# Four shifted tiles of the first chunk made on TensorE from the own rows, with layer 0's weights loaded in two halves behind them

### What is the reference?

```python
prev, direct = x, []
for w, b in ((w0, b0), (w1, b1), (w2, b2)):
    h = prev.shape[1]                       # 40, 64, 64
    wr = w.reshape(128, h, 40)
    out = relu(einsum('bhd,bmd,ohm->bod', prev, x, wr) + b[None, :, None])
    prev = out[:, :64]
    direct.append(out[:, 64:])
y = concatenate(direct, axis=1).sum(-1) @ wl.T
```

### What was edited?

Tiles 0 to 3 of chunk 0's shifted rows are no longer loaded. GpSimd makes `pick`, a matrix of zeros and ones (120 x 147), with a memset and two selects; a slice of it times `own` on TensorE gives a shifted tile in one of the four PSUM tiles that hold `prev0` and `prev1` later. VectorE multiplies each of these tiles with `own` by itself. Layer 0's weights come in two halves (4 and 3 tiles) on SyncE's queue right behind the own rows, and their sums are made in two steps. The first quarter of layer 1's weights moves from SyncE's queue to ScalarE's, where the layer 0 weights were, behind ScalarE's copy of the own rows.

```diff
+EXPANDED = 4
+HALVES0 = ((0, PAIR * 2), (PAIR * 2, T0))
...
+        pick = sb("pick", [P0, P0 + SPT * SPT * (EXPANDED - 1)])
...
+        expanded = prev0 + prev1
...
+        def is_expanded(q, k):
+            return q == 0 and pair(k)[1] <= EXPANDED
...
             def load_own(q):
                 if q >= 1:
                     sp.wait_ge(own_in_psum, q)
+                if q == 1:
+                    sp.wait_ge(z0_made, (EXPANDED + 1) // PAIR)
...
             load_own(0)
+            for i, (a, b) in enumerate(HALVES0):
+                sp.dma_start(w0_sb[:, a * O:b * O], w0a[:, a * O:b * O]).then_inc(w0_here[i], 16)
+                sp.dma_start(w0b_raw[:, a * O:b * O], w0b[:, a * O:b * O]).then_inc(w0_here[i], 16)
             for k in range(PAIRS):
-                load_shifted(0, k)
-            load_weights(sp, w1_raw, w1, O, w1_here[0][0], 0, 0)
+                if not is_expanded(0, k):
+                    load_shifted(0, k)
             load_fields(0, 0)
...
             def product0(q, k):
                 a, b = pair(k)
-                if k == 0:
-                    dve.wait_ge(own_in_psum, q + 1)
-                dve.wait_ge(shifted_here[k], 16 * len(ROWS0) * (q + 1))
+                if is_expanded(q, k):
+                    if k == 0:
+                        dve.wait_ge(own_here, 16 * len(ROWS0))
+                    for t in range(a, b):
+                        dve.wait_ge(expanded_made, t + 1)
+                        last = nc.vector.tensor_tensor(z0[:, t * CHUNK:(t + 1) * CHUNK], own[:, :],
+                                                       expanded[t % len(expanded)][0:P0, :], ALU.mult)
+                    last.then_inc(z0_made, 1)
+                    return
+                dve.wait_ge(own_in_psum, q + 1)
+                dve.wait_ge(shifted_here[k], 16 * len(ROWS0) * (q + int(not is_expanded(0, k))))
...
-            for k in range(PAIRS):
-                a, b = pair(k)
-                dve.wait_ge(w0_here[k], 32)
+            for i, (a, b) in enumerate(HALVES0):
+                product0(0, 2 * i)
+                dve.wait_ge(w0_here[i], 32)
                 nc.vector.tensor_tensor(w0_sb[:, a * O:b * O], w0_sb[:, a * O:b * O], w0b_raw[:, a * O:b * O],
                                         ALU.add).then_inc(w0_summed, 1)
-                product0(0, k)
+                product0(0, 2 * i + 1)
...
+            nc.gpsimd.memset(pick[:, :], 0.0).then_inc(pick_made, 1)
+            columns = pick.shape[1] // SPT
+            for wrap in range(2):
+                pool.wait_ge(pick_made, wrap + 1)
+                by_shift = pick[:, :].rearrange("p (m i) -> p i m", i=SPT)
+                nc.gpsimd.affine_select(by_shift, by_shift, [[-SPT, SPT], [-SPT, columns]], ALU.not_equal, 1.0,
+                                        base=P0 * wrap, channel_multiplier=1).then_inc(pick_made, 1)
...
-            load_w0(0)
             act.dma_start(bias_sb[:], bias).then_inc(small_here, 16)
             act.dma_start(wl_sb[:, 0:3], wl).then_inc(small_here, 16)
             own_to_psum(0)
-            load_w0(1)
-            load_w0(2)
-            load_w0(3)
+            load_weights(act, w1_raw, w1, O, w1_here[0][0], 0, 0)
...
                 if q == 0:
-                    pe.wait_ge(w0_summed, k + 1)
+                    pe.wait_ge(w0_summed, k // 2 + 1)
...
+            def expand(t):
+                if t == 0:
+                    pe.wait_ge(own_here, 16 * len(ROWS0))
+                    pe.wait_ge(pick_made, 3)
+                if t >= len(expanded):
+                    pe.wait_ge(z0_made, (t - len(expanded)) // PAIR + 1)
+                at = SPT * SPT * t
+                nc.tensor.matmul(expanded[t % len(expanded)][0:P0, :], pick[:, at:at + P0], own[:, :],
+                                 start=True, stop=True).then_inc(expanded_made, 1)
...
             for _ in range(WARM_UPS):
                 nc.tensor.matmul(acc0[:, :], direct01[:, 0:O], direct01[:, :], start=True, stop=True)
+            for t in range(min(EXPANDED, len(expanded))):
+                expand(t)
             for k in range(PAIRS):
                 sums0(0, k)
```

### Where does the old version spend its time?

One profiled execution on the slowest core, in us unless ns is written; L12 is line 12 of the kernel. 1 busy time (PEld: TensorE's weight loads), 2 busy tenths in 40 slices (PEclk: granted clock), 3 DMA queues, 4 the chain that ended last, 5 costly groups with the idle time before them and its releaser, 6 DMA issues.

```text
span 499.3 us, 6726 instructions
## 1 busy us (share of the span) xinstructions
PE 481.5 (96%) x2462; PEld 311.4 (62%) x2462; DVE 442.7 (89%) x328; ACT 314.1 (63%) x402; POOL 347.1 (70%) x149
## 2 busy tenths in 40 slices
PE   5699898999999999999999999999999999999998
PEld 2244355677676667667666766766676676666764
DVE  1396899999999998999999999999999999997874
ACT  1233558586675849667675957767595866759340
POOL 0004278887969888796978879697987879698610
PEclk9899899999999999999999999999999999999999
DMA  8999885563636465453645545363555535041000
GB/s 206 238 247 252 218 245 184 165 193 105 201 114 199 131 187 182 127 188 101 218 111 180 184 144 193 95 230 112 158 179 169 179 104 188 0 148 64 1 1 0
DMA packets 24668, 76.67 MB, mean 154 GB/s; under 512 B 4347, under 2 KB 6332, under 8 KB 22588
## 3 DMA queue, kind: packets, MB, share of 16 engines
q1 hardware_dynamic: 23108, 75.38, 50.8%
q10 hardware_dynamic: 1528, 0.87, 0.8%
HBM read 76.23 MB, written 0.00 MB: 153 GB/s over the span
## 4 chain that ended last, share of the span: by engine, by line
PE 87%; SPq 3%; DMA 3%; DVE 3%; ACT 2%; issue 1%; DVEq 0%; ACTq 0%
PE acc L652 26%; PE acc L593 17%; PE acc L627 13%; PE acc L628 13%; PE acc L632 13%; PE acc L618 5%; DMA fields<-xf 3%; DVE z L296 2%; SPq L218 1%; ACT prev L454 1%; SPq L194 1%; DVE z L287 1%; ACT z_hi L436 1%; SPq L235 0%; SPq L209 0%
## 5 line engine op out<-in xcount | busy, mean ns | idle before, releaser
L419 POOL TENSOR_TENSOR z_lo<-z,z_hi 128x1024 fp32r<-128x1024 f32 x144 | 341.3, 2393 | 92.0 <-ACT z_hi L436 90.8
L296 DVE TENSOR_TENSOR z<-prev,fields 128x1024 f32<-128x1024 f32 (+2 forms) x224 | 366.7, 1677 | 36.3 <-ACT prev L448 15.7
L436 ACT CAST z_hi<-z 128x1024 fp32r<-128x1024 f32 x144 | 151.0, 1049 | 75.5 <-PE acc L632 43.0
L652 PE MATMUL acc<-z,w_sb 128*64 128x256 f32 x1280 | 141.4, 380 | 0.0
L627 PE MATMUL acc<-z_hi,w_hi 128*128 128x512 f32 x288 | 121.7, 423 | 0.9 <-ACT prev L454 0.9
L652 PEld LDWEIGHTS acc<-z,w_sb 128*64 128x64 f32 x1280 | 90.6, 137 | 49.4 <-issue 5.4
L628 PE MATMUL acc<-z_hi,w_lo 128*128 128x512 f32 x288 | 113.1, 393 | 0.0
L593 PE MATMUL acc<-z,w_sb 120*128 120x512 f32 x224 | 100.6, 600 | 6.5 <-DVE z L287 6.5
L632 PE MATMUL acc<-z_lo,w_hi 128*128 128x512 f32 x288 | 89.9, 393 | 1.8 <-POOL z_lo L419 1.8
L454 ACT ACTIVATE prev<-acc,bias_sb 32x512 f32<-32x512 f32 x128 | 82.5, 644 | 2.5
L593 PEld LDWEIGHTS acc<-z,w_sb 120*128 120x128 f32 x224 | 42.9, 192 | 56.3 <-issue 55.1
(11 more groups left out here) (33 smaller groups left out, 50.8 us busy)
## 6 DMA issues: line engine op xcount, KB each, us to landing
shifted<-xs SPq DMA_DIRECT2D x48, 384.0 KB
fields<-xf SPq DMA_DIRECT2D x32, 512.0 KB, 5.3
fields<-xf SPq DMA_DIRECT2D x16, 1024.0 KB, 5.3
fields<-xf SPq DMA_DIRECT2D x32, 256.0 KB, 6.4
shifted<-xs SPq DMA_DIRECT2D x48, 96.0 KB
own<-xs SPq DMA_DIRECT2D x16, 192.0 KB
shifted<-xs SPq DMA_DIRECT2D x16, 192.0 KB
own<-xs SPq DMA_DIRECT2D x16, 48.0 KB
```

Source lines behind the costliest of these rows:

```text
L296: return nc.vector.tensor_tensor(z.rearrange("p (t n) -> p t n", n=CHUNK), prev[:, None, :].to_broadcast([128, b - a, CHUNK]), slot[:, at ...
L419: nc.gpsimd.tensor_tensor(z1_lo[:, slot, :], z1[:, slot, :], z1_hi[:, slot, :].bitcast(fp32), ALU.subtract).then_inc(z1_lo_made, 1)
L436: nc.scalar.copy(z1_hi[:, n % RING1, :], z1[:, n % RING1, :]).then_inc(z1_hi_made, 1)
L652: last = nc.tensor.matmul(acc[H * h:H * (h + 1), :], w2_sb[:, j * H:(j + 1) * H], z2[:, at:at + HALF], start=g == 0 and t == a, stop=g == ...
```

### How fast was the old version?

| what | value |
|---|---|
| median of 3 runs | 501.52 us (501.07 to 506.25) |
| the profiled execution's own time | 501.11 us |
| its span | 499.3 us |
| PE busy | 481.5 us (96%) |
| DVE busy | 442.7 us (89%) |
| ACT busy | 314.1 us (63%) |
| POOL busy | 347.1 us (70%) |
| mean DMA rate | 154 GB/s, 76.67 MB in all |

### What was expected?

The prediction took TensorE to bound the kernel, with layer 1's start in chunk 0 hanging on the DMA engines. It summed 501.5 - 4.2 + 0.3 + 0.1 = 497.7 us, range 495.6 to 499.8.

### Faster or slower?

New time over old: 0.9961, so close to no change.

The changed kernel takes 501.29 us (median of 20 runs, 499.37 to 503.0) against 503.22 us (median of 20 runs) for the kernel before: a ratio of 0.9961, with a 95% interval of 0.9942 to 0.998. So it is 0.4% faster, where 0.8% was forecast.

What follows compares the result with a forecast made beforehand.

Steps and rivals of the forecast that it cites:

- carried to the end unshortened: TensorE, busy without a gap from 90 to 480 us, keeps an earlier layer 1 start in chunk 0 whole to the end.
- What the removed bytes give: Start of chunk 0: 0.98 MB less in the queue at 235 GB/s, so the first fields land 4.2 us earlier, near 20.8 us.
- The price of the pieces on TensorE and GpSimd: Layer 0, chunk 0: four selections at 0.86 us each last to 10.3 us, seven tiles of sums to 16.4 us.
- the way to a slower kernel that the prediction named: GpSimd's selection matrix or the own rows come late; layer 0 ends about 8 us later, at 24.4 us; kernel takes 502.5 us.
- layer 0 ready 3 us ahead of the fields: Chunk 0: ScalarE's two output halves end at 17.8 us, fields land near 20.8 us, so layer 0 is off the path.
- The clock: TensorE's longer pause before layer 1 may cost some clock, 0 to 1 us.
- the two terms that it explains: 4.2 us gained from the removed bytes; 0.3 us lost as ScalarE's queue no longer starts a weight load at once.
- The base: Time of the kernel before from which the sum starts: 501.5 us.

### Why was the prediction right in direction and wrong in size?

**The main cause of the measured outcome.** The kernel took 501.29 us against 503.22 us before, 1.9 us less. The change saves about 5 us at the start and loses about 3 us over the rest of the run, because the small selection matrix was placed in SBUF ahead of the own rows and moved every tile behind it up by 608 bytes. With these addresses TensorE takes 29.04 us for a chunk instead of 28.82 us. Two runs show it from both sides. With the matrix placed behind all other tiles, and nothing else altered, the pace was 28.82 us again and the kernel took 497.91 us against 502.87 us, a ratio of 0.9903 (0.9872 to 0.9933) to the kernel before. With nothing but an unused tile of the matrix's size put in its place in the kernel before, the pace was 29.04 us and the kernel took 506.58 us against 503.33 us, a ratio of 1.0072 (1.0044 to 1.01).

**The step that failed: "carried to the end unshortened".** The prediction read that TensorE is busy without a gap from 90 to 480 us, and took it that a lead at the start reaches the end whole. The first half was right, and the changed kernel's TensorE has no gap there either. But an engine that never idles passes on every nanosecond of its own pace. The sum had no term for the pace, though the change put a new tile ahead of those that hold the data of all later products (the weights' tiles stand ahead of it and did not move). The term is 2.68 us over the twelve chunks from the fourth on (348.48 - 345.80 us) and about 0.4 us over the rest of the run (from 440.66 to 499.9 us after, 59.2 us, against 440.43 to 499.3 us before, 58.9 us): about 3.0 us in all.

**What the removed bytes give: right in kind, and a little more than reckoned.** The forecast was that the first fields land about 4 us earlier, near 20.8 us, since four tiles (0.98 MB in all) leave the queue ahead of them. In its first profile the changed kernel started layer 1's products on VectorE at 20.11 us instead of 24.77 us. With the loads in the new order but all seven tiles loaded, VectorE started at 26.05 us, held by the fields. So the removed tiles were worth 26.05 - 20.11 = 5.9 us in these profiles, and the new order took 1.3 us of it back. With the addresses as before the change, the whole was worth 502.87 - 497.91 = 5.0 us in the medians (3.4 to 6.4 us by the interval of the ratio), against the 3.8 us forecast. About 1 us of this goes with the clock: 18 of the 30 runs of the kernel before had a mean granted clock of 0.990 or less, and 2 of these 9. Among runs at 0.993 alone it is 502.5 us (11 runs) against 498.5 us (4 runs), 4.0 us.

**The price of the pieces on TensorE and GpSimd: right.** Four selections took 3.60 us and ended at 10.2 us (forecast 10.3), and layer 0's sums ended at 16.2 us (forecast 16.4). The selection matrix was ready at 2.1 us. None of it stood on the chain of waits, so the way to a slower kernel that the prediction named did not happen.

**A second step that failed: layer 0 ready 3 us ahead of the fields.** Layer 0's relu was forecast to be done by 17.8 us, and so to be off the path; its output was ready at 20.09 us. It waits for the last layer's weights, whose loads now stand on ScalarE's queue behind the eight moved loads of layer 1's weights; two of them were issued at 9.65 and 10.32 us. They held the relu until 18.77 us in one profile of the changed kernel and 17.61 us in another. The second load of the second part of the first fields was issued at 8.9 us and took at most 10.5 us, so it had landed by 19.4 us at the latest; so it was the relu and no longer the fields that layer 1 waited for last, and at least 0.7 us of this wait was on the path in that profile. The relu does not use these weights; the kernel counts their loads and the bias in one semaphore. No run moved these loads, so what that would bring is open.

**The clock.** The prediction allowed 0 to 1 us for a longer pause of TensorE before layer 1, and its sum has 0.1 us beside the two terms that it explains. In the first profile the pause was 2.70 us, the granted clock was 0.83 in the stretch from 20 to 30 us (part of it at 1.2 GHz instead of 2.4 GHz), and layer 1's first run took 19.10 us instead of 17.41 us: 1.7 us. In a second profile of the same kernel the pause was 1.19 us and the run took 17.40 us. With two more unused products ahead of it the pause was 1.85 us and the run took 17.41 us, but the median, 501.49 us against 500.0 us for the unaltered kernel, was no better. The length of the pause alone does not decide it: with an unused tile of 640 bytes added to the kernel before, the pause was 3.10 us and the run took 17.40 us. The Trainium skill ("TensorE: Matmul & The Clock Gate", Part 1) says that the point at which the clock changes is not set by the kernel alone and shifts from run to run of one kernel. The two profiles of the same kernel agree with that, since the clock fell in one (19.10 us) and not in the other (17.40 us). The times go with the granted clock: of the 32 runs of the changed kernel, the 19 with a mean granted clock of 0.993 or less took 502.0 us in the median, and the 13 with 0.996 or more took 499.6 us. The first profile had 0.993 and the second 0.997. But the mean counts falls anywhere in the run, so how often one hits layer 1's first run is not settled.

**The base.** The prediction started from 501.5 us, the median of three runs; over twenty runs the kernel before took 503.22 us. Of the 3.6 us between 497.7 us forecast and 501.29 us measured, 1.7 us is this, and 1.9 us is the difference between a gain of 3.8 us and one of 1.9 us.

### What carries over to other kernels?

A change that adds even a small tile moves every tile allocated behind it, and on a kernel that TensorE bounds for hundreds of microseconds this can cost more than half of what the change brings (3.0 of 5.0 us here): put new tiles behind the old ones, or compare with a kernel in which only a pad of the same size is added. When an early lead is gone at the end and the busy engine shows no gap, measure its pace: take one operation that comes once per chunk, and compare the distance between its first and last start in both traces. And when loads are moved to another queue, look at what stood there behind them: small loads can become the last wait.

### What did the runs show of the hardware?

The pace of the split (fp32r) layer 1 products depended on where the tiles lay in SBUF, though every operand and instruction was the same. Their undisturbed neighbours stood 229 ns apart with the tiles as before, except in one half of layer 1 in every second chunk (1.40 us for six steps, 233 ns), and 234 ns apart throughout with the tiles 608 bytes further up, while layer 0's plain products (6.17 us for fourteen records) and layer 2's (380 ns each) did not change. A move by 640 bytes gave 29.00 us per chunk, one by 608 bytes 29.04 us, and none 28.82 us, by turns 28.75 and 28.88 us. So both steps occur in one execution at one placement, and more of the products take the long one after the move; no run shows that the old placement is the best. The Trainium skill ("TensorE: Matmul & The Clock Gate", "Wait — 56ns, not 53.3ns?") gives 215.7 ns from start to start for 512 columns at the full clock; the split products here were above that in both placements, at 229 and 234 ns, with PEclk at 1.00. The Trainium skill ("SBUF — State Buffer", "SBUF: two separate sides") says that TensorE has ports of its own and waits for no other engine there. No run here tells whether the 5 ns come from reading the data that stream through TensorE or from other engines' accesses. The tiles of layer 1's weights lie ahead of the added tile and did not move; which of the moved tiles matters was not tried. What is shown is that the addresses alone make the difference, by the kernel before with only a pad added.
